# A two-layer decoder on one core: scattered expert tiles, fp16 scores with early normalising, and a negation moved between engines

### What is the reference?

```python
# layer 0, experts: x is layer-normed first
top2_vals, top2_idx = top_k(x @ Wg + bg, 2)
combine = einsum('btk,btke->bte', softmax(top2_vals), one_hot(top2_idx, 8))
h = gelu(einsum('btd,edh->bteh', x, W1) + b1)          # H = 512
y = einsum('bteh,ehd->bted', h, W2) + b2
x = x + layer_norm(x + einsum('bted,bte->btd', y, combine), gamma, beta)
# layer 1, self attention: 16 query heads of 64, one key and value head
q, k, v = xn @ w_q.T, xn @ w_k.T, xn @ w_v.T
sim = where(causal, -max, einsum('bhid,bjd->bhij', q, k))
out = einsum('bhij,bjd->bhid', softmax(sim), v) @ w_out.T
x = x + layer_norm(out, lno_g, lno_b)
# layer 1, cross attention: softmax over the 12 largest of 128 scores of a row
```

### What was edited?

Layer 0's routing and dense experts become one stage. It finds each token's two experts, gives each expert whole tiles of 128 slots (40 tiles in each half of the sequences, padding included), scatters the normed rows into them, runs the tiles through the weights that the registers point to, and gathers and sums the two results of a token. Biases enter as products with three bf16 parts. Four products whose result is not used run ahead of the first tile. The slots are cleared during the first attention. Self attention of layer 1 computes its scores from fp16 parts, divides the exponentials by their sum before they are turned, weighs the values by products that give the heads already turned, and adds part of its output gain on GpSimd. In cross attention ScalarE negates the maxima.

```diff
-def layer0_attention(nc, a, xres, scratch):
+def layer0_attention(nc, a, xres, scratch, xs):
...
+            sp.wait_ge(zeros_ready, 1)
             with sp.Fori(0, TURNS) as i:
                 for s in range(SL):
 
                     sp.wait_ge(t.cg_ps.sem[s], t.cg_ps.at(i, -1))
                     sp.dma_start(cx[:, s, :], a.ctx_1024[i * SL + s]).then_inc(ctx_in.sem[s], 16)
+                for k in range(2):
+                    sp.dma_start(xs[bass.ds((i * 2 + k) * (16 * P), 16 * P), :].rearrange("(p r) d -> p (r d)", p=P),
+                                 zeros[:, :]).then_inc(cleared, 16)
+            sp.wait_ge(cleared, 16 * 2 * TURNS)
...
-def normed_and_turned(nc, ctx, name, xres, xall, number_of_experts):
...
-        select(pe, GROUPS - 1, product)
...
+def layer0_experts(nc, a, xres, acc, xs, ys):
...
+    E, KEPT, TG, CH = 8, 2, 4, 4
+    HALVES = 2
+    SB = NSEQ // HALVES
+    TILES = SB * KEPT + E
+    RING = 2
+    TPT = RING * TG
+    TURNS = TILES // TPT
+    LEAD = 2
+    UNITS, WR = 2 * E, 4
+    QUAD, CR = 4, 2
+    QUADS = NSEQ // QUAD
+    HID4 = CH * P
+    WARM = 4
+    STRIDE = 4 * HID4
+    BIG = 3.0e38
...
+        def stream_turn(i, last, rows, tile, done):
+
+            for t in range(TPT):
+                if t % TG == 0 and not (last and t):
+                    rows(i + t // TG // (RING - 1), (t // TG + 1) % RING)
+                if not (last and t + LEAD >= TPT):
+                    tile(i + (t + LEAD) // TPT, (t + LEAD) % TPT)
+                done(i, t)
...
-            sp.wait_ge(zeros_ready, 1)
-            for k in range(16):
-                sp.dma_start(xs[k * 16 * P:(k + 1) * 16 * P, :].rearrange("(p r) d -> p (r d)", p=P),
-                             zeros[:, :]).then_inc(cleared, 16)
-            sp.wait_ge(cleared, 16 * 16)
...
+            def load(i, r):
+                sp.wait_ge(rows_ps, i * RING + (r + 1))
+                sp.dma_start(xg[:, r, :, :], rows_of(xs, i, r)).then_inc(rows_in[r], 16)
+
+            def save(i, r):
+                sp.wait_ge(y_ready, i * RING + (r + 1 + RING))
+                sp.dma_start(rows_of(ys, i, r), yo[:, r, :, :]).then_inc(y_out[r], 16)
+
+            for h in range(HALVES):
+                sp.wait_ge(scattered[h], 16 * SB * KEPT)
+                for r in range(RING):
+                    load(h * TURNS, r)
+                    if h:
+                        save(h * TURNS - 1, r)
+                with sp.Fori(h * TURNS, (h + 1) * TURNS - 1) as i:
+                    for r in range(RING):
+                        load(i + 1, r)
+                        save(i, r)
+            for r in range(RING):
+                save(HALVES * TURNS - 1, r)
...
+            for h in range(HALVES):
+                pool.wait_ge(address_ready, h + 1)
+                for q in range(h * SB, (h + 1) * SB):
+                    for k in range(KEPT):
+                        pool.indirect_dma_start(xs, bass.IndirectOffsetOnAxis(ap=address[:, q, k:k + 1], axis=0),
+                                                xn[:, q, :], None).then_inc(scattered[h], 16)
+                    if q == SB - 2:
+                        pool.sem_inc(nearly, 1)
+
+            for b in range(QUADS):
+                h = b // (QUADS // HALVES)
+                if b % (QUADS // HALVES) == 0:
+                    for r in range(RING):
+                        pool.wait_ge(y_out[r], 16 * ((h + 1) * TURNS + 1))
+                pool.wait_ge(combined, b + 1)
+                for q in range(QUAD):
+                    for k in range(KEPT):
+                        pool.indirect_dma_start(yg[:, b % CR, q, k, :], None, ys[0:(h + 1) * TILES * P, :],
+                                                bass.IndirectOffsetOnAxis(ap=address[:, b * QUAD + q, k:k + 1], axis=0)
+                                                ).then_inc(gathered[b % CR], 16)
...
+            def x_low(i, r):
+                dve.wait_ge(xh_ready, i * RING + (r + 1))
+                dve.wait_ge(up_ps, i * TPT + (r * TG + TG))
+                dve.tensor_tensor(xl[:, r, :], turned[r][:, :], xh[:, r, :], ALU.subtract).then_inc(xl_ready, 1)
+
+            def hidden_low(i, t):
+                dve.wait_ge(hh_ready, i * TPT + (t + 1))
+                dve.wait_ge(down_ps, i * TPT + (t + 1))
+                dve.tensor_tensor(hl[:, t % 4, :], hidden[:, t % 4, :], hh[:, t % 4, :], ALU.subtract).then_inc(hl_ready, 1)
+
+            def results(i, t):
+                if t % TG == TG - 1:
+                    r = t // TG
+                    dve.wait_ge(down_ps, i * TPT + (t + 1 + 4))
+                    dve.wait_ge(y_out[r], i * 16 + 16)
+                    dve.tensor_copy(yo[:, r, :, :].rearrange("p j d -> p (j d)"), bank[6 + r][:, :]).then_inc(y_ready, 1)
+
+            def combine(b):
+                dve.wait_ge(gathered[b % CR], 16 * QUAD * KEPT * (b // CR + 1))
+                for k in range(KEPT):
+                    for q in range(QUAD):
+                        n = b * QUAD + q
+                        m = dve.scalar_tensor_tensor(acc[:, n, :], yg[:, b % CR, q, k, :], gate[:, n, k:k + 1],
+                                                     xn[:, n, :] if k == 0 else acc[:, n, :], ALU.mult, ALU.add)
+                    if k < KEPT - 1:
+                        steps.mark(m)
+                        steps.after()
+                m.then_inc(combined, 1)
...
+            def x_high(i, r):
+                act.wait_ge(rows_ps, i * RING + (r + 1 + RING))
+                act.wait_ge(up_ps, i * TPT + (r * TG + TG))
+                act.copy(xh[:, r, :], turned[r][:, :]).then_inc(xh_ready, 1)
+
+            def activate(i, t):
+                act.wait_ge(up_ps, i * TPT + (t + 1 + 8))
+                act.wait_ge(hl_ready, i * TPT + (t + 1))
+                act.activation(hidden[:, t % 4, :], bank[2 + t % 4][:, :], ACT.Gelu).then_inc(hidden_ready, 1)
+                act.wait_ge(hidden_ready, i * TPT + (t + 1 + 4))
+                act.wait_ge(down_ps, i * TPT + (t + 1))
+                act.copy(hh[:, t % 4, :], hidden[:, t % 4, :]).then_inc(hh_ready, 1)
+
+            def nothing(i, t):
+                pass
+
+            stream(act, HALVES * TURNS - 1, x_high, activate, nothing)
+            stream_turn(HALVES * TURNS - 1, True, x_high, activate, nothing)
...
-def experts(nc, ctx_name, w1_dram, w2_dram, b1_dram, weight, xall, acc, n_experts, chunks, func):
...
+            def weight(v, kind, part, c):
+                return packed[:, bass.ds(v + (kind * 2 + part) * HID4 + c * P, P)]
...
+            def up(i, t, v):
+                r, cols = t // TG, slice(t % TG * P, (t % TG + 1) * P)
+                pe.wait_ge(xl_ready, i * RING + (r + 1 + RING))
+                pe.wait_ge(hidden_ready, i * TPT + (t + 1))
+                for c in range(CH):
+                    out = bank[2 + t % 4][:, c * P:(c + 1) * P]
+                    for n, (w, x) in enumerate(((0, xh), (1, xh), (0, xl))):
+                        pe.matmul(out, weight(v, 0, w, c), x[:, r, cols], start=n == 0, stop=False)
+                    m = pe.matmul(out, rows3[:, bass.ds(v + c * P, P)], ones[0:3, :], start=False, stop=True)
+                m.then_inc(up_ps, 1)
+
+            def down(i, t, v):
+                pe.wait_ge(hl_ready, i * TPT + (t + 1 + 4))
+                if t % TG == 0:
+                    pe.wait_ge(y_ready, i * RING + (t // TG + 1))
+                out = bank[6 + t // TG][:, t % TG * P:(t % TG + 1) * P]
+                for c in range(CH):
+                    cols = slice(c * P, (c + 1) * P)
+                    for n, (h, w) in enumerate(((hh, 0), (hh, 1), (hl, 0))):
+                        pe.matmul(out, h[:, t % 4, cols], weight(v, 1, w, c), start=c == 0 and n == 0, stop=False)
+                pe.matmul(out, ones[0:3, :], rows3[:, bass.ds(v + HID4, P)], start=False, stop=True).then_inc(down_ps, 1)
...
+            def turn(i, last):
+                v = experts_of(i * TPT, TPT if last else TPT + LEAD)
...
+            pe.wait_ge(unit_low, UNITS)
+            pe.wait_ge(bias_in, 48)
+            pe.wait_ge(whose_ready, HALVES)
+            pe.wait_ge(nearly, 1)
+            for _ in range(WARM):
+                pe.matmul(bank[6][:, :], ident[:, :], xn[:, 0:TG, :].rearrange("p j d -> p (j d)"), start=True, stop=True)
+            turn_tiles(0, 0)
+            v = experts_of(0, LEAD)
+            for t in range(LEAD):
+                up(0, t, v[t])
+            with pe.Fori(0, HALVES * TURNS - 1) as i:
+                turn(i, False)
+            turn(HALVES * TURNS - 1, True)
...
-    PERIOD = 16.0
+    PERIOD = 17.0
...
+            [task for pair in range(2) for task in (
+                ("pe", ("scores", pair), 2.2, [("dve", "keys_low")] if pair == 0 else [("act", ("exps", 1))]),
+                ("dve", ("row_max", 2 * pair), 0.7, [("pe", ("scores", pair))]),
+                ("dve", ("row_max", 2 * pair + 1), 0.7, [("pe", ("scores", pair))]),
```

(202 more changed lines are left out.)

691 lines of the change are left out of this document (286 added, 405 removed).

### What did one profiled run look like?

One profiled execution on the slowest core, in us unless ns is written; L12 is line 12 of the kernel. 1 busy time (PEld: TensorE's weight loads), 2 busy tenths in 40 slices (PEclk: granted clock), 3 DMA queues, 4 the chain that ended last, 5 costly groups with the idle time before them and its releaser, 6 DMA issues. The chain is left out here.

```text
span 2515.0 us, 52834 instructions
## 1 busy us (share of the span) xinstructions
PE 1938.6 (77%) x16854; PEld 1511.6 (60%) x16855; DVE 1721.3 (68%) x5990; ACT 1448.7 (58%) x3664; POOL 578.1 (23%) x670
## 2 busy tenths in 40 slices
PE   4889898669999959999999947777777665088730
PEld 3666666647667748888888835555554444066620
DVE  1777776437677746666666649999999977466652
ACT  1888888139889935555555526667666651244310
POOL 1000000110100001111111112222222224773646
PEclk8999999559999979999999965656566655599875
DMA  4000000610000000000000000000000001565532
GB/s 95 6 7 5 5 6 2 248 46 10 17 12 10 2 25 1 1 0 0 0 0 0 0 12 6 4 5 4 5 4 5 2 1 44 183 210 185 183 113 56
DMA packets 92364, 95.57 MB, mean 38 GB/s; under 512 B 24338, under 2 KB 68546, under 8 KB 90178
## 3 DMA queue, kind: packets, MB, share of 16 engines
q1 hardware_dynamic: 74818, 60.31, 7.9%
q0 software_dynamic: 8192, 16.79, 2.2%
q10 hardware_dynamic: 9216, 16.78, 1.8%
HBM read 49.79 MB, written 44.06 MB: 37 GB/s over the span
## 5 line engine op out<-in xcount | busy, mean ns | idle before, releaser
L970 DVE TENSOR_TENSOR f_hidden_low<-f_hidden,f_hidden_high 128x512 f16<-128x512 f32 x256 | 185.7, 731 | 107.2 <-ACT f_hidden_high L1087 106.6
L1317 ACT ACTIVATE s_ex<-s_bank,s_nmx 128x128 f32<-128x128 f32 x512 | 146.4, 369 | 159.9 <-DVE s_nmx L1272 159.9
L1543 POOL TENSOR_TENSOR c_sc<-c_over,c_ex 128x512 f32<-128x512 bf16 x128 | 148.6, 1161 | 378.6 <-DVE c_over L1621 291.5
L1682 ACT ACTIVATE c_ex<-c_sc,c_nmx 128x128 f32<-128x128 f32 x512 | 163.5, 391 | 64.2 <-POOL c_sc L1543 53.4
L1083 ACT ACTIVATE f_hidden<-f_up,f_b 128x512 f32<-128x512 f32 x256 | 174.9, 683 | 22.0 <-PE f_up L1040 21.8
L1211 POOL TENSOR_TENSOR s_rstd<-s_mom,s_neghalf 128x1 f32<-128x1 f32 x128 | 70.3, 549 | 491.0 <-DVE s_mom L179 491.0
L511 ACT ACTIVATE eh<-eh,nmx 128x128 f32<-128x128 f32 x512 | 163.9, 397 | 24.8 <-DVE nmx L438 24.8
L1052 PE MATMUL f_down<-f_w_high,f_hidden_high 128*128 128x128 f16 x1024 | 175.1, 219 | 1.2 <-DVE f_hidden_low L970 1.2
L1052 PE MATMUL f_down<-f_w_low,f_hidden_high 128*128 128x128 f16 x1024 | 175.0, 219 | 0.0
L1052 PE MATMUL f_down<-f_w_high,f_hidden_low 128*128 128x128 f16 x1024 | 174.9, 219 | 0.0
L1087 ACT CAST f_hidden_high<-f_hidden 128x512 f16<-128x512 f32 x256 | 158.2, 618 | 8.1
(11 more groups left out here) (377 smaller groups left out, 5657.6 us busy)
## 6 DMA issues: line engine op xcount, KB each, us to landing
slots_in<-r_zeros SPq DMA_DIRECT2D x16, 1024.0 KB
e_xg<-slots_in SPq DMA_DIRECT2D x64, 256.0 KB, 3.1
slots_out<-e_yo ACTq DMA_DIRECT2D x64, 256.0 KB
f_w<-in_L_ffn_W SPq DMA_DIRECT2D x16, 256.0 KB, 3.0
e_staged<-in_L_ffn_keys SPq DMA_DIRECT2D x16, 256.0 KB, 3.6
e_staged<-in_L_ffn_values SPq DMA_DIRECT2D x16, 256.0 KB, 3.7
xres<-in_x SPq DMA_DIRECT2D x4, 512.0 KB, 6.1
cx<-in_ctx SPq DMA_DIRECT2D x32, 64.0 KB, 1.8
```

Of the source, the lines that this page charges most:

```text
L970: eng.tensor_tensor(hidden_parts[1][:, n % RING, c, :], hidden[:, n % RING, c, :], hidden_parts[0][:, n % RING, c, :], ALU.subtract).then_ ...
L1317: m = act.activation(ex[:, s, h * P:(h + 1) * P], bank[s][g % 2][:, h % HG * P:(h % HG + 1) * P], ACT.Exp, bias=nmx[:, s, h:h + 1])
L1543: pool.tensor_tensor(sc[:, s, g * 512:(g + 1) * 512].rearrange("p (h k) -> p h k", h=HG), over[:, s, :, :], ex[:, s, :].rearrange("p (h k) ...
L1682: m = act.activation(ex[:, s, h % HG * P:(h % HG + 1) * P], sc[:, s, h * P:(h + 1) * P], ACT.Exp, bias=nmx[:, s, h:h + 1])
```

### What were the times without the change?

| | us |
|---|---|
| median of three runs | 2514.39 (2511.84 to 2517.56) |
| the profiled execution | 2516.77, span 2515.0 |
| busy in the span: TensorE, VectorE, ScalarE, GpSimd | 1938.6, 1721.3, 1448.7, 578.1 |

### Did it help?

New time over old: 0.9656, so faster.

The kernel with the change takes 2428.28 us (median of four runs, 2424.02 to 2435.69) against 2515.97 us of the kernel before on the same chip (four runs, 2511.84 to 2520.95). The ratio is 0.9656, with a 95% interval of 0.9631 to 0.9681. So it is faster by 88 us; the forecast was 2274 us, in a range of 2205 to 2345.

A forecast was written before the change was run, and what follows sets the result against it. TensorE was taken to bound dense experts and self attention, VectorE cross attention. Layer 0's experts: 85 + 195 + 38 = 318 us against 473, 155 less; 2514 - 155 - 45 (self attention) - 40 (cross attention) = 2274 us, range 2205 to 2345.

The forecast's parts named there:

- the price of a tile: Layer 0's experts: 30 products a tile at 70 to 95 ns; 80 tiles take 168 to 228 us, likeliest 195.
- The way to the slower side: Layer 0's tiles: 29 register-address products issue singly at some 230 ns, 552 us of tiles, about 2630 us; slower 0.04.
- Head and tail: Layer 0's expert stage: the time ahead of the tiles, 85 us, and behind them, 38 us.
- The 85 us forecast ahead of the tiles: Layer 0's experts: some 45 us of norm, choice and addresses, then 32 scatters of 997 ns, with landings about 85 us.
- The 38 us forecast behind them: Layer 0's experts: 32 gathers of much the scatters' length after the tiles, 38 us with landing and sum.
- The clearing of the slots: Clearing, which filled the DMA in 441 to 503 us, moves under the first attention, where queues are nearly empty.
- the 45 us that the sum of the forecast takes off for this stage: Self attention of layer 1, held by TensorE (busy 62.3 of 63 us): 45 us less.
- 40 of 47 us: Cross attention of layer 1: VectorE loses 47 us of negations, some returns as waits, so 40 us less.

### Why was the prediction wrong?

The direction was right, and the size was not: 88 us instead of 240, outside the range. The step that failed is the price of a tile in layer 0's expert stage.

**The main cause: a tile costs 3.83 us and not 2.4.** The prediction took 70 to 95 ns for each of the 30 products of a tile, 195 us for 80 tiles. They took 306 us, and with 89 us ahead and 53 us behind, the new stage lasts 448.7 us where routing and dense experts lasted 453.4. With two causes taken away, small bias products among large ones and weight addresses from registers, the 80 tiles took 145.1 us. Three costs make up the difference, and they are not simply added:

- Each bias product reads 3 rows and stands between products over 128. Around it the weight loads stop, as if the array emptied, and some 0.2 us is lost for each of five in a tile (0.22 us at the half clock, 0.21 at the full one). Where the bias products read 128 rows, 125 of them zero, their idle time of 0.20 us ahead of the load was gone. In the trace of the kernel after, the loads of neighbours over 128 rows show no idle time (603.43 and 603.51 us), and the load for 3 rows behind them waits 0.20 us. With the bias products of a tile put side by side, four of them took 0.46 us together behind one gap, so it is the change of row count that costs, not the product over 3 rows.
- Each product of a tile with expert weights takes their address from a register. With the array's gaps gone these products still came 83 ns apart at the full clock, and 56 ns apart with fixed addresses; at the turns of the loop, which holds eight tiles and reads ten register values, TensorE idled for 1.44 to 1.66 us in the run with 128 rows (at nine of its ten turns), and not at all in the run with fixed addresses. So at the full clock the tile with registers and gaps takes 3.1 us, the one with registers and without the gaps 3.1 us, the one with the gaps and without registers 2.75 us, and the one with neither 1.7 us. By these four figures the issue of products with register addresses and the emptying run side by side: taking away one alone saves 0 or 0.35 us a tile, and both 1.4.
- In the change the granted clock was 0.50 from 550 to 670 us and in most of the windows from 720 to 790 us, with TensorE busy nearly all the time. At 4.4 us a tile there and 3.1 at 1.00, 306.4 us are some 45 tiles at the half clock and 35 at the full one (an estimate from these two rates), so the half clock cost about 60 us. Either repair alone gave most of that back: with the row change gone the clock was 0.91 and more from 540 to 780 us, the tiles took 250.8 us and the kernel 2366.19 us; with fixed addresses the clock was 1.00 from 600 us on, the tiles took 237.4 us and the kernel 2355.21 us (one run). Only both together brought 145.1 us of tiles, 161 us less than the change, and a kernel of 2261.67 us. Besides the 60 us, about 101 us of those 161 are the fall from 3.1 to 1.8 us a tile. What held the clock down is not shown by itself: the run with fixed addresses had the same gaps and reached the full clock.

The trace of before had much of the answer. In layer 1's experts, also with register addresses, a tile of seven records took 63 / 79 = 0.80 us, 114 ns a record with all gaps, at which 80 tiles of 30 would take 274 us; the prediction took the 95 ns of busy time and put its height down to the fp32 transposes (300 ns a record there, against 228 to 237 of the others). And the first attention before has bias products over 3 rows too: 32 of their weight loads have 4.2 us of idle time ahead of them, 0.13 us each.

```profile
L679 PEld LDWEIGHTS bank<-row,ones 3*128 3x128 bf16 x32 | 2.9, 91 | 4.2 <-issue 0.7
```

**The way to the slower side had the right mechanism at the wrong size.** Products with register addresses were to issue at 230 ns one by one. The records of such products in layer 1's experts before are 231 to 241 ns long (2102 to 2420 us), but they overlap, and one came every 114 ns. In the runs, where they held the tile, they came 83 ns apart, 3.1 us a tile and 250 us for all. That alone would not have reached 306 us.

**Head and tail.** The 85 us forecast ahead of the tiles were 89: the first scatter started 39 us into the stage instead of 45, but scatters start every 1.27 us and not every 1.0. The 38 us forecast behind them were 53: gathers start every 1.25 us, since each is followed by 0.30 us of issue, and 32 of them take 40 us. The stage before was taken to end near 918 us; it ended at 902, as the first 12 us of the next stage are weight loads. Routing and dense experts were so taken for 473 us where they were 453, and the gain for 20 us too much. The clearing of the slots, moved under the first attention (DMA share 0.01 to 0.02 from 60 to 420 us before), was to cost nothing there; the first two attentions took 4.1 us more, and no run shows whether that is the clearing.

**Self attention gave more than forecast, 73 us instead of 45.** In the steady part a sequence takes 14.2 us instead of 16.3. Scores and weighing are what shrank. Groups by line in the kernel after, self attention from 980 to 1330 us, and last the window of all score products together (busy us and records of TensorE, clock, DMA share, GB/s):

```profile
L1342 POOL TENSOR_TENSOR s_ex<-s_ex,s_rcp 128x512 f32<-128x512 f32 x98 | 103.7, 1058 | 57.6 <-DVE s_rcp L1417 57.3
...
L1528 PE MATMUL s_bank<-s_pt,s_va 128*64 128x512 f32 x200 | 48.4, 605 | 0.0
...
L1506 PE MATMUL s_bank<-s_kth,s_qth 64*128 64x128 f16 x398 | 37.2, 221 | 0.0
L1506 PE MATMUL s_bank<-s_ktl,s_qth 64*128 64x128 f16 x398 | 36.7, 219 | 0.0
L1506 PE MATMUL s_bank<-s_kth,s_qtl 64*128 64x128 f16 x398 | 36.6, 218 | 0.0
...
980.00:1330.00 350.00, 42.69 (x1194) 0.98 0.00 0
```

The three groups of score products overlap in time, as the products of two heads start within 5 ns of each other on 64 rows each, so their busy times do not add up. Together they hold TensorE for 42.7 us in some 25 sequences, 1.7 us each, where the fp32 ones took 4.7 (149.7 us of the earlier trace rows over 32 sequences). Weighing falls from 4.0 us (128.2 of the earlier trace rows) to 1.9, and the turning of the results, 1.0 us, is gone. TensorE's busy time falls from 16.1 to 11.8 us a sequence, so it no longer fills the stage (49.0 us of 60); GpSimd takes the division (1.06 us for four heads, with 57.3 us of waiting to spare), and the clock is 0.98 over the stretch. No run shows the 45 us that the sum of the forecast takes off for this stage, and no row of before gives them; the runs showed 73.1 us, with scores and weighing at 3.7 us a sequence where they had taken 8.7. Of what TensorE saved, about half came through in the pace of the stage (2.1 of 4.3 us a sequence).

**Cross attention gave 17 us instead of 40.** VectorE lost 31.0 us of negations in a stretch of 21 sequences, 1.5 us each, but the stage of 32 went only from 607.8 to 591.1 us, 0.5 us each. What VectorE gained it partly waits away: its idle time rose from 28.6 us in 377 to 39.1 us in 363, and the wait for ScalarE's copies of the scores from 4.6 to 12.4 us. ScalarE now does the negating, 18.1 us in that stretch; that this is what makes its copies late was not tested. That VectorE holds the stage was right (busy 348.4 of 377 us before and 323.9 of 363 after); the share of its saving that comes through was taken as 40 of 47 us and was 17.

### What carries over to other kernels?

Price a product from the records per us of a stretch that is built alike, gaps included, and not from its busy time: here a TensorE that the profile shows as busy for all of the 120 us from 550 to 670 made a record only every 147 ns, at a granted clock of 0.50. Keep products of one row count together, or pad a small one with zero rows: here that was worth 62 us for 400 small bias products, nearly all of it through the clock, as the tile at the full clock stayed at 3.1 us. Where two limits run side by side, one repair shows little (3.1 and 2.75 us a tile at the full clock), and only both show what was there (1.7).

### What did the runs show of the hardware that was not expected?

- A TensorE that the profile shows as busy without a break did not keep the clock up. From 550 to 670 us it is busy in every 10 us and the granted clock is 0.50, although behind the four unused products it had been 0.84 from 540 to 550 us. The same products without the changes of row count ran at 0.91 and more from the start.
- What TensorE did before the clock fell: among the tiles of the kernel after it fell three times, each time behind an idle stretch of 1.0 to 1.5 us at the start of a turn (from 547.8, 709.1 and 739.3 us on), while three other such stretches, of 0.7 to 1.0 us, brought no fall. It came back only after 126, 17 and 51 us of products with gaps. With the bias over 128 rows it fell behind five of ten such stretches and was back each time within 4 us. With fixed addresses there was no idle stretch from 544 to 777 us, and from 584 us on the clock stayed at 1.00 in spite of the gaps. What the idle turns and what the gaps do to the clock, no run tests apart.
- Products over 128 columns, each with its own weight load, ran 56 ns apart with fixed addresses (350 records in 20 us, transposes among them), and 83 ns apart with register addresses. The 83 ns are from the run without the gaps; in the kernel after, with the gaps, products with register addresses too stand 56 ns apart at times (681.17 to 681.61 us, eight products behind the first), and why is not shown.
